# A planned order for eight cores: tokens and context early in the DMA queue, one bf16 store per unit, more zero products

## The chip, the cores and the metric

The kernel runs on all 8 cores of one Trainium2 chip. Each core has its own 256 tokens (two tiles of 128 rows) and all of the weights; no core talks to another. The metric is the device time in microseconds of the slowest of the eight cores.

## The reference

The input `x` has 32 sequences of 64 tokens with 512 values, and `ctx` the same shape. Four blocks follow one another, and each adds to `x`:

```python
x = x + tanh(g_xattn[0]) * autocorrelation(layernorm(x), ctx, ctx)
x = x + tanh(g_ffn[0])   * low_rank_experts(layernorm(x), A, B, Wq, keys)
x = x + tanh(g_xattn[1]) * attention(layernorm(x), ctx, Wq, Wk, Wv, Wo)
x = x + tanh(g_ffn[1])   * ffn_fp8(layernorm(x), W0, bias0, W1, bias1)
```

- The first block correlates queries and keys by Fourier transforms of length 64, keeps the 8 largest lags of each channel, takes their softmax, and adds up the values shifted by these lags. Its work here is a chain of small products with tables of sines and cosines.
- The second gates 64 experts of rank 8 by the 16 largest router scores.
- The third is attention with 16 heads of 96 over 128 keys and values (context and own rows) in 4 groups.
- The fourth is a feed-forward layer of width 1792 whose inputs, hidden values and weights are rounded to fp8 in chunks of 128. Each chunk is scaled by its largest absolute value over 448 (which is at least 0.0001 over 448) and scaled back.

## The kernel before

Five engines run five instruction lists that are written out by hand, line by line, as a planner would emit them (`block.sync`, `gpsimd`, `tensor`, `scalar` and `vector`, from L1254 on). Every engine works through its list in that order, and semaphores tie the lists together: a step whose wait isn't met blocks all that stands behind it on its engine. All DMAs are issued by SyncE, in one list as well.

The work has two threads that are woven together.

**The model's thread** goes through the blocks tile by tile, `t` = 0 and 1: `mix` (autocorrelation), `moe` (experts), `attn` and `ffn`. In `mix`, VectorE normalises the tokens to `q_n` (L223), TensorE takes the spectra of the context (`spectra_k`, L368) and of the queries (`spectrum_q`, L376), ScalarE copies the latter (`q_hat`), VectorE multiplies them (`products`, L468), and TensorE goes back to lags (`correlate`, L387). VectorE finds the 8 largest values and marks them (`top_find`, `top_mark`, L482 and L488), ScalarE takes exponentials, and VectorE weighs them (`top_weigh`, L496 to L503). TensorE turns the weights (`turn`, L424) and takes their spectrum (`of_w`, L396), `wide` (L406) gives the spectrum of the values, `wide_products` (L476) multiplies, and `back` (L413) transforms back. `update` (L510) adds the result to the tokens `xs`. In `moe` the last large step of VectorE is `weigh` (L634). In `attn`, `queries` (L726), `of_context` and `of_rows` (L734, L740), `score` (L773), `turn_p` (L792), `attend` (L811) and the output product in twelve chunks (`output`, L784) are TensorE's; `largest` (L904) is VectorE's first step behind the scores, and `attn_dve.update` (L919) its last. ScalarE takes `attended` out of PSUM. In `ffn`, VectorE rounds the input in `rounded_x` (L1110 to L1122; semaphore `ffn_xq` counts 9 steps per tile, of which the sixth is L1112), TensorE turns it (`turn_x`, L975), multiplies with the first weights (`up`, L996), turns the rounded hidden values (`turn_d`, L1009) and multiplies with the second weights (`down`, L1021).

**The weights' thread** (`prep`) rounds the two fp8 weight matrices on the chip, in 14 units of 128 x 1024 values, over the first 150 us. For each unit `raw` loads it; VectorE takes the largest value of each chunk (`scales`, L269 to L276, which ends with a transpose of these values into `u_row`); ScalarE divides (`scaled`, L284, eight instructions); VectorE finds the powers of two (`powers`, L298 and L301) and adds (`added`, L307); GpSimd subtracts (`rounded`, L313); TensorE turns the unit into bank 7 (`turn`, L325); VectorE multiplies by the largest values (`turned`, L333) and writes `w01`. For this last step the largest values must lie along the free dimension of every partition. So `store_largest` (L1192) stores them to DRAM, in four DMAs of 1 KB, and `spread_largest` (L1198) reads them back broadcast to all 128 partitions, 4 KB in each, into the place in `w01` where the result will be. The rings are short: three units raw, two scaled.

`warm` (L1176) is a helper that waits for a semaphore and then multiplies a 128 x 128 block of zeros by 512 columns of zeros, `products` times, into a bank that is free. Nothing reads the result; it keeps TensorE busy. Before the change it stands at the very start (nine products), and from L1478 on, in the last tile's feed-forward layer.

## Time and profile before

| | us |
|---|---|
| median of 3 runs | 200.66 |
| lowest and highest run | 199.67 and 220.71 |
| the profiled execution | 199.74 |
| its span on the slowest core (core 0) | 197.0 |
| its spans over the 8 cores | 193.6 to 197.0 |

The profile is of one execution. The span runs from the first to the last instruction of a core, and the 2.74 us between it and the execution's own time lie around it. TensorE is busy for 173.1 us of the span, VectorE for 154.1, ScalarE for 121.9, GpSimd for 37.8.

### The profile page before, as it was taken

What the parts mean: (1) busy time and instruction counts of PE and PEld (TensorE: products, weight loads), DVE (VectorE), ACT (ScalarE), POOL (GpSimd) and SP (SyncE); (2) the same over time, 40 slices, a digit from 0 to 9 for tenths busy, and PEclk for the clock granted to TensorE, in tenths of its full rate; (3) what the DMA queues carried; (4) which work ended last, traced back from release to release, by engine and by line L of the source; (5) the groups of instructions that cost most, each with busy time, mean ns of one, the idle gap of its engine ahead of it and who ended that gap; (6) DMA issues with size and microseconds to landing.
All of it is one profiled execution on the core that took longest, in us unless ns stands there. A gap on an engine that the chain in (4) does not pass through costs nothing.

```text
span 197.0 us, 3027 instructions; the slowest of 8 cores (193.6 to 197.0 us)
## 1 busy us (share of the span) xinstructions
PE 173.1 (88%) x931; PEld 111.8 (57%) x931; DVE 154.1 (78%) x353; ACT 121.9 (62%) x378; POOL 37.8 (19%) x39
## 2 busy tenths in 40 slices
PE   7199383989999999999999999799968999999982
PEld 2125270336444499697987999655644455645551
DVE  2778959788997799894899998699873388946981
ACT  2416627525419128666995899997394599437971
POOL 1063004011241144162004443140410000100000
PEclk9859755599999999999999999999996999999999
DMA  6975788953069801767399926260000000000002
GB/s 119 286 201 90 201 215 219 340 151 105 1 208 282 307 7 42 176 168 209 58 159 269 387 95 214 9 205 5 0 2 0 0 0 0 3 0 0 0 2 106
DMA packets 12691, 23.85 MB, mean 121 GB/s; under 512 B 2306, under 2 KB 2563, under 8 KB 12676
## 3 DMA queue, kind: packets, MB, share of 16 engines
q1 hardware_dynamic: 12676, 23.67, 43.6%
q8 instruction: 7, 0.11, 0.2%
q14 instruction: 8, 0.07, 0.1%
HBM read 23.08 MB, written 0.58 MB: 120 GB/s over the span
## 4 chain that ended last, share of the span: by engine, by line
PE 59%; DVE 19%; ACT 12%; issue 4%; DMA 3%; POOL 2%; SPq 0%; ACTq 0%; DVEq 0%; POOLq 0%
PE bank L784 12%; PE bank L734 6%; PE bank L726 5%; PE bank L996 4%; ACT u_scaled L284 4%; PE bank L773 4%; DVE u_largest L269 3%; PE bank L387 3%; DMA u_raw<-in_W 3%; PE bank L740 3%; PE bank L406 2%; PE bank L413 2%; PE bank L559 2%; PE bank L325 2%; DVE u_scaled L307 2%
## 5 line engine op out<-in xcount | busy, mean ns | idle before, releaser
L313 POOL TENSOR_TENSOR u_power<-u_scaled,u_power 128x1024 bf16<-128x1024 f32 x14 | 29.9, 2134 | 76.8 <-DVE u_scaled L307 76.8
L284 ACT ACTIVATE u_scaled<-u_raw,prep_small 128x128 f32<-128x128 bf16 x112 | 34.9, 393 | 10.5 <-DVE prep_small L275 6.8
L784 PE MATMUL bank<-wo,a_o 128*128 128x512 f32 x48 | 24.0, 635 | 2.2 <-ACT a_o L869 2.2
L726 PE MATMUL bank<-a_nT,wqkv 128*128 128x128 f32 x192 | 22.6, 276 | 0.0
L726 PEld LDWEIGHTS bank<-a_nT,wqkv 128*128 128x128 f32 x192 | 22.1, 192 | 0.6 <-issue 0.5
L269 DVE TENSOR_REDUCE u_largest<-u_raw 128x8 f32<-128x1024 bf16 x14 | 17.0, 1212 | 5.2 <-DMA u_raw<-in_W 5.2
L333 DVE SCALAR_TENSOR_TENSOR w<-w,bank 128x1024 fp32r<-128x1024 f32 x14 | 17.0, 1215 | 0.9 <-DMA w<-unit_largest 0.8
L307 DVE TENSOR_TENSOR u_scaled<-u_scaled,u_power 128x1024 f32<-128x1024 f32 x14 | 17.1, 1219 | 0.1
L784 PEld LDWEIGHTS bank<-wo,a_o 128*128 128x128 f32 x48 | 8.7, 196 | 10.0 <-issue 7.7
L1176 PE MATMUL bank<-zeros 128*128 128x512 bf16 x45 | 13.4, 432 | 1.0 <-POOL zeros L1318 1.0
L1134 DVE TENSOR_REDUCE small<-f_act 128x4 f32<-128x512 bf16 (+1 forms) x8 | 4.9, 616 | 10.5 <-ACT f_act L1048 10.5
L229 POOL TENSOR_TENSOR rstd<-mv,eps_power 128x1 f32<-128x1 f32 x8 | 2.7, 336 | 54.0 <-DVE mv L217 54.0
L325 PEld LDWEIGHTS bank<-ident_bf,u_power 128*128 128x128 bf16 x112 | 7.6, 101 | 8.5 <-POOL u_power L313 5.0
L325 PE MATMUL bank<-ident_bf,u_power 128*128 128x128 bf16 x112 | 9.0, 226 | 3.4 <-POOL u_power L313 3.4
L856 ACT ACTIVATE a_p<-bank,a_bias 128x128 f32<-128x128 f32 x32 | 11.3, 387 | 0.1
L298 DVE TENSOR_SCALAR u_power<-u_scaled 128x1024 uint16<-128x1024 uint16 x14 | 9.3, 666 | 0.4 <-ACT u_scaled L284 0.4
L1079 ACT ACTIVATE f_scaled<-f_act,small 128x128 f32<-128x128 bf16 x28 | 8.9, 391 | 0.2 <-DVE small L1140 0.2
L1068 ACT ACTIVATE f_diag<-ident_sb,small 128x128 fp32r<-128x128 f32 x28 | 8.9, 391 | 0.0
L387 PE MATMUL bank<-tab,prod 128*128 128x64 f32 x32 | 5.7, 351 | 3.6 <-DVE prod L468 3.6
L773 PE MATMUL bank<-a_k,a_q 96*128 96x128 f32 x64 | 7.7, 278 | 1.2 <-ACT a_q L834 1.2
L996 PE MATMUL bank<-w,f_xT 128*128 128x512 f32 (+1 forms) x32 | 8.7, 392 | 0.0
L904 DVE TENSOR_REDUCE a_max<-bank 128x4 f32<-128x512 f32 x8 | 5.5, 689 | 3.9 <-PE bank L773 3.9
(151 smaller groups left out, 342.8 us busy)
## 6 DMA issues: line engine op xcount, KB each, us to landing
w<-unit_largest SPq DMA_DIRECT2D x14, 512.0 KB, 6.2
u_raw<-in_W SPq DMA_DIRECT2D x14, 256.0 KB, 5.4
wqkv<-in_Wqkv SPq DMA_DIRECT2D x1, 3072.0 KB, 14.2
wo<-in_Wo SPq DMA_DIRECT2D x1, 3072.0 KB, 19.1
wqkv<-in_Wqkv SPq DMA_DIRECT2D x1, 1536.0 KB, 9.8
low_a<-in_A SPq DMA_DIRECT2D x1, 1024.0 KB, 15.7
low_b<-in_B SPq DMA_DIRECT2D x1, 1024.0 KB, 18.1
unit_largest<-u_row SPq DMA_DIRECT2D x56, 1.0 KB
```

What stands on the lines that cost most here:

```text
L269: dve.tensor_reduce(u_abs[:, r, :], u_raw[:, r, :, :], AX.X, ALU.max, apply_absolute_value=True)\
L284: last = act.activation(u_scaled[:, u % SCALED, c, :], u_raw[:, r, c, :], ACT.Copy, scale=u_inv[:, r, c:c + 1])
L307: dve.tensor_tensor(part, part, u_power[:, u % RING, :, :], ALU.add).then_inc(prep_sum, 1)
L313: pool.tensor_tensor(power, u_scaled[:, u % SCALED, :, :], power, ALU.subtract).then_inc(prep_q, 1)
L325: last = pe.transpose(bank[7][:, :].bitcast(BF16)[:, k * P:(k + 1) * P], u_power[:, u % RING, k, :], ident_bf)
L333: dve.scalar_tensor_tensor(out=w01[:, :, u, :], in0=w01[:, :, u, :].bitcast(F32), scalar=LEAST, in1=bank[7][:, :].bitcast(BF16).rearrange( ...
L726: last = pe.matmul(bank[m][:, g * P:(g + 1) * P], wqkv[:, c, block], a_nT[:, t, c, :], start=(c == 0), stop=(c == KD - 1))
L734: last = pe.matmul(to[:, m * P:(m + 1) * P], wqkv[:, c, block], source(c), start=(c == 0), stop=(c == KD - 1))
L773: last = pe.matmul(bank[j][:, i * P:(i + 1) * P], a_q[0:HD, b, h:h + 2, :], a_k[0:HD, t, h // GROUP, b * P:(b + 1) * P], start=True, stop= ...
L784: last = pe.matmul(bank[4][:, :], a_o[:, k, :, :], wo[:, k, :], start=(k == 0), stop=(k == WO_CHUNKS - 1))
L996: last = pe.matmul(bank[g][:, 0:(b - a) * P].rearrange("p (u n) -> p u n", n=P), f_xT[:, c, :], w0[:, a:b, c * P:(c + 1) * P], start=False ...
L1176: pe.matmul(bank[free][:, :].rearrange("p (k c) -> p k c", c=P), zeros, zeros.unsqueeze(1).broadcast_to([P, 4, P]), start=True, stop=True)
```

## The change

The program computes the same function. There are four edits.

1. The largest values are kept in bf16 (`u_largest`, `u_row`, `unit_largest`), and the scratch tensor in DRAM has 32 rows for a unit in place of 8. One DMA stores a unit's values (8 KB, of which the first 8 rows are read again) where there were four.
2. `spread_largest` reads bf16: 2 KB in each partition, into the half of `w01` that belongs to the second matrix, and `turned` reads it from there.
3. All five lists have a new order. In SyncE's, the first tokens follow the first raw unit, and the first context (`mixed`, and `context`, its transposed copy) comes ahead of the second tokens.
4. The calls of `warm` are new: 89 products in place of 45. There are 16 at the start and 39 more in the first two blocks, many of them tied to the stages that TensorE waits for, four ahead of the second tile's output, and the others in the last tile's feed-forward layer in new places.

```diff
-        u_largest = take("u_largest", [P, 3, BLOCK])
-        u_row = take("u_row", [P, 3, BLOCK])
+        u_largest = take("u_largest", [P, 3, BLOCK], BF16)
+        u_row = take("u_row", [P, 3, BLOCK], BF16)
...
-        unit_largest = nc.dram_tensor("unit_largest", (KF, 2 * KD, P), F32, kind="Internal").ap()
+        unit_largest = nc.dram_tensor("unit_largest", (KF, BLOCK, P), BF16, kind="Internal").ap()
...
-                dve.scalar_tensor_tensor(out=w01[:, :, u, :], in0=w01[:, :, u, :].bitcast(F32), scalar=LEAST,
+                dve.scalar_tensor_tensor(out=w01[:, :, u, :], in0=w01[:, 1, u, :].bitcast(BF16).rearrange("p (h c) -> p h c", h=2), scalar=LEAST,
...
                 sp.wait_ge(prep_scale, 4 * u + 4)
-                for b in range(P // BLOCK):
-                    sp.dma_start(unit_largest[u][:, b * BLOCK:(b + 1) * BLOCK],
-                                 u_row[b * BLOCK:b * BLOCK + 2 * KD, u % RING, :]).then_inc(largest_stored[u % RING], 16)
+                sp.dma_start(unit_largest[u].rearrange("k (b c) -> b k c", c=BLOCK),
+                             u_row[:, u % RING, :]).then_inc(largest_stored[u % RING], 16)
...
-                sp.dma_start(w01[:, :, u, :].bitcast(F32),
-                             unit_largest[u].rearrange("(h k) p -> h (k p)", h=2).unsqueeze(0).broadcast_to([P, 2, D]))\
+                sp.dma_start(w01[:, 1, u, :].bitcast(BF16),
+                             unit_largest[u][0:2 * KD, :].rearrange("k p -> (k p)").unsqueeze(0).broadcast_to([P, 2 * D]))\
                   .then_inc(largest_spread[u], 16)
...
             load.raw(sp, 0)
+            load.tokens(sp, 0)
+            load.raw(sp, 1)
             load.first_tables(sp)
-            load.raw(sp, 1)
-            load.tokens(sp, 0)
             load.mixed(sp, 0)
+            load.context(sp, 0)
             load.tokens(sp, 1)
...
-            warm(pe, zeros_ready, 1, 3, 9)
+            warm(pe, zeros_ready, 1, 3, 16)
             mix_pe.spectra_k(pe, 0)
+            warm(pe, zeros_ready, 1, 6, 3)
+            warm(pe, prep_power, 2, 6, 1)
             mix_pe.spectrum_q(pe, 0)
...
             attn_pe.attend(pe, 1, 0)
+            warm(pe, ffn_xq, 6, 0, 4)
+            attn_pe.output(pe, 1, 0)
```

The following pieces are from the instruction lists of both kernels; `x4` counts equal instructions in a row.

TensorE, the start of the list before: `q_n` are the normalised tokens, `tab` the tables, `prod` the products of spectra, `weight` and `wT` the weights of the lags, and `zeros` marks the zero products.

```order
L1176 MATMUL bank<-zeros 128x512 x9
L368 MATMUL bank<-ctx_sb,tab 128x512 x2
L376 MATMUL bank<-q_n,tab 128x512 x2
L406 MATMUL bank<-ctx_sb,tab 128x512 x2
L387 MATMUL bank<-tab,prod 128x64 x8
L368 MATMUL bank<-ctx_sb,tab 128x512 x2
L376 MATMUL bank<-q_n,tab 128x512 x2
L325 MATMUL bank<-ident_bf,u_power 128x128 x8
L387 MATMUL bank<-tab,prod 128x64 x8
L424 MATMUL bank<-ident_sb,weight 128x128 x4
L396 MATMUL bank<-wT,tab 128x512 x2
```

The same place in the list of the changed kernel:

```order
L387 MATMUL bank<-tab,prod 128x64 x8
L325 MATMUL bank<-ident_bf,u_power 128x128 x8
L368 MATMUL bank<-ctx_sb,tab 128x512 x2
L376 MATMUL bank<-q_n,tab 128x512 x2
L1176 MATMUL bank<-zeros 128x512 x14
L424 MATMUL bank<-ident_sb,weight 128x128 x4
L1176 MATMUL bank<-zeros 128x512 x2
L396 MATMUL bank<-wT,tab 128x512 x2
L387 MATMUL bank<-tab,prod 128x64 x8
L1176 MATMUL bank<-zeros 128x512 x5
```

The second `correlate` (L387) now stands behind the first tile's `turn` and `of_w` (L424, L396), and zero products stand where TensorE waits for the other engines.

VectorE, from the first tile's powers of unit 1 to the first use of `w_hat`, before:

```order
L298 TENSOR_SCALAR u_power<-u_scaled 128x1024
L301 TENSOR_SCALAR u_power<-u_power 128x1024
L468 TENSOR_TENSOR prod<-q_hat,bank 128x512 x2
L496 SCALAR_TENSOR_TENSOR weight<-left,power 128x512
L499 TENSOR_REDUCE total<-weight 128x8
L501 RECIPROCAL inverse<-total 128x8
L503 TENSOR_TENSOR weight<-weight,inverse 128x512
L482 MAX largest<-corr 128x8 x8
L484 TENSOR_SCALAR below<-largest 128x8
L488 MATCH_REPLACE left<-largest,corr 128x64 x8
L307 TENSOR_TENSOR u_scaled<-u_scaled,u_power 128x1024
```

And in the changed kernel:

```order
L298 TENSOR_SCALAR u_power<-u_scaled 128x1024
L301 TENSOR_SCALAR u_power<-u_power 128x1024
L496 SCALAR_TENSOR_TENSOR weight<-left,power 128x512
L499 TENSOR_REDUCE total<-weight 128x8
L501 RECIPROCAL inverse<-total 128x8
L503 TENSOR_TENSOR weight<-weight,inverse 128x512
L468 TENSOR_TENSOR prod<-q_hat,bank 128x512 x2
L307 TENSOR_TENSOR u_scaled<-u_scaled,u_power 128x1024
```

The second tile's products (L468) moved from ahead of the first tile's weighing to behind it; the second tile's search (L482) moved behind the first `wide_products`.

TensorE, around the second tile's `attend` (L811) and first `output` chunks (L784), as the difference of the lists:

```order
 L811 MATMUL bank<-a_pT,a_v 96x256 x8
-L325 MATMUL bank<-ident_bf,u_power 128x128 x8
-L784 MATMUL bank<-wo,a_o 128x512 x2
+L1176 MATMUL bank<-zeros 128x512 x4
+L784 MATMUL bank<-wo,a_o 128x512
 L975 MATMUL bank<-f_xdiag,f_xq 128x128 x4
 L784 MATMUL bank<-wo,a_o 128x512
```

The last unit's turn (L325) has gone from here to behind the first `up`, and four zero products, which wait for `ffn_xq` to reach 6, stand ahead of the output.

## Rows read from the trace of the kernel before

**Rows 1.** The page's heading, its busy times, and the granted clock in 40 slices of 4.9 us

```profile
span 197.0 us, 3027 instructions; the slowest of 8 cores (193.6 to 197.0 us)
...
PE 173.1 (88%) x931; PEld 111.8 (57%) x931; DVE 154.1 (78%) x353; ACT 121.9 (62%) x378; POOL 37.8 (19%) x39
...
PEclk9859755599999999999999999999996999999999
```

**Rows 2.** The view of the cores: span and mean granted clock

```profile
core 0: 197.0 us, clock 0.929
...
core 4: 194.9 us, clock 0.963
```

**Rows 3.** TensorE's timeline, 0 to 28 us: start, duration, line, operation, count, idle before it

```profile
0.99 4.02 PE L1176 MATMUL bank<-zeros 128*128 128x512 bf16 x9 [0.99 <-POOL zeros L1318]
9.36 2.08 PE L368 MATMUL bank<-ctx_sb,tab 64*128 64x512 f32 x4 [4.35 <-DMA ctx_sb<-in_ctx]
11.70 2.08 PE L376 MATMUL bank<-q_n,tab 64*128 64x512 f32 x4 [0.27 <-DVE q_n L223]
...
15.77 2.00 PE L387 MATMUL bank<-tab,prod 128*128 128x64 f32 x16 [0.28 <-DVE prod L468]
...
18.66 1.02 PE L376 MATMUL bank<-q_n,tab 64*128 64x512 f32 x4
...
23.59 3.67 PE L387 MATMUL bank<-tab,prod 128*128 128x64 f32 x16 [3.36 <-DVE prod L468]
```

**Rows 4.** VectorE's timeline, 8 to 41 us, same columns

```profile
8.70 0.69 DVE L215 BATCH_NORM_STATS2 stats<-xs 128x6 f32<-128x512 f32 x1
...
11.10 0.55 DVE L223 TENSOR_SCALAR q_n<-xs,mv,rstd 128x512 f32<-128x512 f32 x1 [0.45 <-POOL rstd L231]
...
23.46 0.68 DVE L496 SCALAR_TENSOR_TENSOR weight<-left,power 128x512 f32<-128x512 f32 x1
...
37.33 1.28 DVE L476 TENSOR_TENSOR wprod<-w_hat,bank 128x512 f32<-128x512 f32 x2 [1.36 <-PE bank L406]
...
40.82 0.74 DVE L510 SCALAR_TENSOR_TENSOR xs<-bank,gates,xs 128x512 f32<-128x512 f32 x1
```

**Rows 5.** VectorE's timeline, 71 to 168 us

```profile
71.02 0.75 DVE L634 SCALAR_TENSOR_TENSOR m_zg<-bank,m_sum,m_gate 128x512 f32<-128x512 f32 x1
...
94.38 0.69 DVE L904 TENSOR_REDUCE a_max<-bank 128x4 f32<-128x512 f32 x1 [2.58 <-PE bank L773]
...
146.02 0.43 DVE L1112 TENSOR_SCALAR f_xpower<-f_x 128x512 uint16<-128x512 uint16 x1
...
167.19 0.75 DVE L919 SCALAR_TENSOR_TENSOR xs<-bank,gates,xs 128x512 f32<-128x512 f32 x1 [0.47 <-PE bank L784]
```

**Rows 6.** TensorE's timeline around the second tile's output, core 0

```profile
142.01 3.67 PE L811 MATMUL bank<-a_pT,a_v 128*96 128x256 f32 x16
...
148.34 3.51 PE L784 MATMUL bank<-wo,a_o 128*128 128x512 f32 x4 [2.21 <-ACT a_o L869]
...
172.08 2.55 PE L1176 MATMUL bank<-zeros 128*128 128x512 bf16 x11
```

**Rows 7.** The output's first chunks on core 4

```profile
147.86 1.98 PE L784 MATMUL bank<-wo,a_o 128*128 128x512 f32 x4 [2.23 <-ACT a_o L869]
```

**Rows 8.** Groups by form: line, operation, count, busy us, mean ns

```profile
L307 DVE TENSOR_TENSOR u_scaled<-u_scaled,u_power 128x1024 f32<-128x1024 f32 x14 | 17.1, 1219 | 0.1
L333 DVE SCALAR_TENSOR_TENSOR w<-w,bank 128x1024 fp32r<-128x1024 f32 x14 | 17.0, 1215 | 0.9 <-DMA w<-unit_largest 0.8
...
L298 DVE TENSOR_SCALAR u_power<-u_scaled 128x1024 uint16<-128x1024 uint16 x14 | 9.3, 666 | 0.4 <-ACT u_scaled L284 0.4
```

**Rows 9.** DMA issues: count, KB each, median us from issue to landing

```profile
w<-unit_largest SPq DMA_DIRECT2D x14, 512.0 KB, 6.2
...
unit_largest<-u_row SPq DMA_DIRECT2D x56, 1.0 KB
```

**Rows 10.** Waits of the DMA queue's own engine: total us, times, longest

```profile
SPq L1198 <- DMA unit_largest<-u_row: 11.8, 8, 5.5
```

More of the change, by code:

```diff
@@ L1266, in _ @@
             load.store_largest(sp, 1)
-            load.gate_values(sp)
+            load.spread_largest(sp, 0)
+            load.experts_a(sp)
+            load.spread_largest(sp, 1)
             load.raw(sp, 3)
-            load.context(sp, 0)
-            load.router_keys(sp)
-            load.spread_largest(sp, 0)
+            load.experts_b(sp)
+            load.raw(sp, 4)
             load.store_largest(sp, 2)
-            load.raw(sp, 4)
+            load.raw(sp, 5)
+            load.context(sp, 1)
@@ L1427, in _ @@
             attn_pe.score(pe, 1, 1)
+            prep.turn(pe, 9)
             attn_pe.score(pe, 1, 2)
@@ L1447, in _ @@
             attn_pe.turn_p(pe, 1, 3)
+            prep.turn(pe, 12)
             attn_pe.attend(pe, 1, 1)
@@ L1460, in _ @@
             ffn_pe.up(pe, 0, 3)
+            attn_pe.output(pe, 1, 2)
             attn_pe.output(pe, 1, 3)
@@ L1665, in _ @@
             mix_dve.wide_products(dve, 0, 0)
-            prep.scales(dve, 3)
+            mix_dve.top_find(dve, 1)
+            mix_dve.top_mark(dve, 1)
             mix_dve.wide_products(dve, 0, 1)
@@ L1713, in _ @@
             prep.powers(dve, 8)
-            prep.turned(dve, 6)
-            attn_dve.weights(dve, 0, 2)
-            prep.added(dve, 8)
-            prep.turned(dve, 7)
-            prep.scales(dve, 10)
-            prep.powers(dve, 9)
+            prep.added(dve, 8)
+            prep.turned(dve, 5)
+            prep.scales(dve, 10)
+            attn_dve.weights(dve, 0, 2)
+            prep.powers(dve, 9)
+            prep.added(dve, 9)
+            prep.turned(dve, 6)
+            prep.scales(dve, 11)
             attn_dve.weights(dve, 0, 3)
-            prep.added(dve, 9)
-            prep.turned(dve, 8)
-            prep.scales(dve, 11)
             prep.powers(dve, 10)
             prep.added(dve, 10)
-            prep.turned(dve, 9)
+            prep.turned(dve, 7)
             prep.scales(dve, 12)
@@ L1729, in _ @@
             prep.added(dve, 11)
+            prep.turned(dve, 8)
             prep.scales(dve, 13)
-            prep.powers(dve, 12)
-            attn_dve.largest(dve, 1, 0)
-            attn_dve.largest(dve, 1, 1)
-            prep.added(dve, 12)
-            prep.turned(dve, 10)
-            attn_dve.largest(dve, 1, 2)
+            attn_dve.largest(dve, 1, 0)
+            prep.turned(dve, 9)
+            attn_dve.largest(dve, 1, 1)
+            attn_dve.largest(dve, 1, 2)
+            prep.turned(dve, 10)
+            prep.powers(dve, 12)
             attn_dve.largest(dve, 1, 3)
             attn_dve.weights(dve, 1, 0)
-            prep.turned(dve, 11)
             attn_dve.weights(dve, 1, 1)
-            prep.powers(dve, 13)
             attn_dve.weights(dve, 1, 2)
             attn_dve.weights(dve, 1, 3)
+            prep.added(dve, 12)
+            prep.turned(dve, 11)
+            attn_dve.update(dve, 0)
+            statistics(dve, "ffn", 0)
+            prep.powers(dve, 13)
+            ffn_dve.scales_x(dve, 0)
+            ffn_dve.rounded_x(dve, 0)
             prep.added(dve, 13)
             prep.turned(dve, 12)
-            attn_dve.update(dve, 0)
-            statistics(dve, "ffn", 0)
-            ffn_dve.scales_x(dve, 0)
-            ffn_dve.rounded_x(dve, 0)
             prep.turned(dve, 13)
```

320 lines of the change are left out of this document (163 added, 157 removed).

## The prediction

> **What bounds the kernel now.** I read the page first. TensorE is busy for 173.1 of 197.0 us, VectorE for 154.1, and the granted clock is full in most slices, but at five to nine tenths in the second to eighth, and at six in one late slice [rows 1]. So TensorE carries the time wherever it has work, and there are two places where its clock is low. Then the cores: the slowest is core 0, with the lowest mean clock; core 4 ends 2.1 us earlier [rows 2].
>
> TensorE's timeline shows what the first 40 us are: not work but a chain through four engines. It waits 4.35 us for the context and then for `q_n`; the first `correlate` starts at 15.77, and the second at 23.59 after another 3.36 us of waiting [rows 3]. The durations tell the clock. Four instructions of `spectrum_q` take 2.08 us at 11.70 and 1.02 us at 18.66; `correlate` takes 2.00 and then 3.67 us. Both pairs are 1.2 GHz against 2.4 GHz. The page's clock row is wrong in its first slice: the nine zero products at 0.99 take 0.43 us each, the step of 512 columns at 1.2 GHz, though full clock is written there.
>
> VectorE's timeline gives the same stretch as milestones: the tokens' statistics wait until 8.70 behind the second raw unit, `q_n` is done at 11.65, the first weighing starts at 23.46, the second pair of wide products waits 1.36 us for TensorE, and the first tile's residual is written at 41.56 (40.82 + 0.74) [rows 4]. From there to 145 us TensorE hardly pauses. VectorE's later milestones are: the second tile's gate at 71.77, the first scores at 94.38 after 2.58 us of waiting, the rounding's sixth step at 146.45, and the second tile's update at 167.19 [rows 5]. The tail from 167.19 to the end of the span, 29.8 us, is a chain of single steps.
>
> The other low clock is at 148.34: after `attend` and a gap of 2.21 us, two chunks of the output take 3.51 us on core 0 [rows 6], but 1.98 us on core 4 [rows 7]. Not every core falls there.
>
> **The change part by part.** I walked the new lists with the old durations.
>
> *Start.* With the tokens second in the queue, the statistics no longer stand behind unit 1's scales. But `q_n` still stands behind unit 1's scales and unit 0's powers on VectorE, so it ends at about 10.8, not 11.65. The context is the fifth transfer in both lists, with the same bytes ahead, so `spectra_k` stays at 9.4. Sixteen products last to between 6.5 us (if the clock rises after the ninth) and 8.0 us (16 x 0.43 + 0.99), so TensorE is idle for 1.4 to 2.9 us before the context in place of 4.35, and I take the clock as full from there. `spectrum_q` then needs 1.02, and `correlate` starts at 14.3 (the statistics of tile 1 now stand ahead of the products): 1.5 us gained.
>
> *First tile.* The second tile's products (1.28 us, as the pair at 37.33 [rows 4]) go behind the weighing, so the weighing that started at 23.46 starts at 20.8: 2.6 us. Zero products fill the waits up to `turn`. The lags' spectrum then comes before the second `correlate`, at 24.8, and that `correlate` at full clock needs 2.0 us in place of 3.67. The pair of wide products at 37.33 starts at 31.3: 6.0 us. The second weighing and the residual behind it take as long as before: residual at 35.7 in place of 41.56, **5.8 us gained**. Of this about 3 us are clock (1.06 on `spectrum_q`, 1.67 on `correlate`, some on `wide`), the rest is order.
>
> *Through the experts.* TensorE reaches the first tile's attention, all other work counted equal, 4.9 us earlier (the 5.8, less 0.9 of new waits for VectorE's normalising and gate). VectorE ends the second gate at 65.2 in place of 71.77, but has one unit less behind it (one reduce 1.2 and its small steps 0.5, powers 1.15, add 1.2, turned 1.2: 5.25, the long ones by [rows 8], where powers are 0.67 and a second pass). So VectorE is only 1.25 us ahead. Its slack of 2.58 us at the scores [rows 5] covers a part.
>
> *Attention.* The first scores begin at 88.9, but the second tile's context values now stand between the second and third of them, and VectorE ends them 1.5 us earlier than before. Until the next scores VectorE has one unit's powers and turned less to do (2.3 us), and ScalarE holds back unit 13. ScalarE sets the pace there, with about 31.6 us of work from the first exponential to the next tile's. The first `output` starts 4.2 us earlier and `attend` ends 3.7 us earlier than the 145.68 of before (142.01 + 3.67, [rows 6]): **3.7 us**. So 2.1 of the first 5.8 are lost on the way.
>
> *Clock at the second output.* Four zero products wait for the sixth rounding step. That step hangs on the first tile's output and moves with it, from 146.45 to 142.3; the output's operands move with `attend`, from 148.34 to 144.6; so they lie in the gap. Queued behind that wait are the output, `turn_x` and all of `up`, so if VectorE were later than 144.6, each us would be one on the path. They keep 2.4 GHz: two chunks in 1.98 rather than 3.51 us [rows 6, 7], and with the turn that follows it 1.5 to 1.8. With the last unit's turn moved behind the first `up`, the update comes at 162.0 in place of 167.19: **5.2 us in all**.
>
> *Tail.* 29.8 us stay. Its products change place, but VectorE and ScalarE set it; eleven zero products cost 2.55 us at most [rows 6], in gaps. I take 0, bounds -0.7 (a chunk of `down` behind `turn_x`) and +0.7.
>
> *Stores and spreads.* The spread is half of 512 KB, landing 6.2 us in the middle; 56 issues become 14 [rows 9]. VectorE waited 0.8 us for a spread in all [rows 8], SyncE 11.8 us for stores [rows 10]. I take 0, between a gain of 0.8 and a loss: a store is now 128 rows of 64 B where four had 32 of 128 B, and if its wait grew to twice 11.8 us over 14 units, a raw unit would come 0.8 us later, each time with slack. The Trainium skill, "DMA: Bandwidth & Descriptors", Specifications, speaks against this edit: rows under 512 B are read, modified and written. By that rule the stores would be slower, and the sum would lie near the 0.8 us of loss; this trace has no landing time for them. `turned` keeps its 1.2 us [rows 8]: its operand shrinks, but its output has as many elements. The ends are 0.55 us less for each (the pass over bf16 of L298 needs 0.67) and 0.2 more, and I take 0, the value of its own row.
>
> The Trainium skill's "TensorE: Matmul & The Clock Gate", Part 1, says that the throttled clock is the default and activity releases it. The 0.43 us products in the first slice agree, against the page's clock row [rows 1, 3]. If the row were right, the seven added products would give nothing; by the rule they may.
>
> The sum: span 197.0 - 5.2 = 191.8. With the 2.74 us around it that is **194.5 us** against this execution's 199.74, and 3.1% under the median of 200.66. Core 4, which gains no clock at 148, would end at 194.9 - 3.7 = 191.2, so core 0 or one like it stays the slowest.
>
> **The rivals.**
>
> *VectorE is the bound (27%).* It is busy 154.1 us and I find it only 1.25 us ahead after the experts. If the slack at the scores isn't there, because `turned` and `powers` now come in denser blocks ahead of `largest`, only 1.25 us and the clock's 1.5 reach the end: 199.74 - 2.75 = 197.0. Against it: 2.58 us of waiting at 94.38 [rows 5].
>
> *The early gain is passed on whole (12%).* ScalarE's unit 13 behind the exponentials, and no loss on the way: 5.8 + 1.75 = 7.5, so 192.2. Against it is VectorE's missing unit.
>
> *The zero products don't lift the clock (4%).* They are short bursts of 2 to 4 with waits between; if the clock still falls from 22 to 39 us, only the order's part stays of the early gain, and with it 199.74 - 1.2 = 198.5. For it speaks that nine products at the start lifted nothing by 9.36 [rows 3]; against it the tail, where such bursts go with a full clock from 172 us on [rows 1, 6].
>
> *Slower (5%).* The products are queued in order ahead of real work. At 1.2 GHz each costs 0.43 us, and some 18 stand straight on the chain before the first residual (four ahead of `correlate`, two ahead of `of_w`, five ahead of unit 1's turn, seven around the second tile's): 7.7 us, where at 2.4 GHz it is 0.22 each, half hidden. With the clock low the order's 2 to 3 us stay, so 199.74 + 7.7 - 2.5 - 1.5 = 203.4. It decides as soon as more than about 12 of them aren't in a wait and the clock hasn't risen by 25 us.
>
> **How the numbers follow.** Forecast 52%, own range 192.8 to 196.4. The range 191.8 to 198.6 takes in the larger gain in part and VectorE as bound, and leaves out the slower case. A difference of 2% is about what a measurement of this kernel can tell from none, and it lies near 196.5. Faster: most of the forecast (0.47), the larger gain (0.12), a little of VectorE's case (0.03). Same: the rest of these and the low clock. Slower: the last rival and a little more, 0.05.
>
> **What would show it.** Right: `spectrum_q` for tile 0 in about 1.0 us; granted clock 1.00 from 10 to 45 us; the first residual at 35.7, and the second `correlate` in 2.0 us behind `of_w`; the second gate at about 65; `attend` of tile 1 ending at 142; two output chunks in under 2 us on all cores; the update at 162; a tail of 29.8. Wrong: the residual later than 38, a wait of the zero products at `ffn_xq` that ends after the output's operands, VectorE without a gap at the scores, or a store whose wait blocks SyncE's raw units.

## The result, and the profile after

The changed kernel is faster: **0.968 of the kernel before, 95% interval 0.960 to 0.976**, 193.9 us (192.7 to 194.05) where the kernel before takes 199.5 to 200.7. Its profiled execution took 192.70 us, with a span of 190.9. (In three of its six executions two cores, 4 and 5 or 6 and 7, ran at a lower granted clock and ended at 206 to 208 us while the others stayed at 190 to 192; such executions are left out of every ratio, the table below says none where that leaves a kernel without an interval, and a row that is read from one die alone names its cores.)

The page of the changed kernel, cut to the rows that answer [rows 1] (span, busy times, granted clock in slices of 4.8 us), then the view of the cores for [rows 2]:

```profile
span 190.9 us, 3074 instructions; the slowest of 8 cores (189.5 to 190.9 us)
...
PE 177.4 (93%) x975; PEld 110.9 (58%) x975; DVE 151.2 (79%) x353; ACT 121.1 (63%) x378; POOL 36.9 (19%) x39
...
PEclk9999999999999999999999999999999999999999
```

```profile
core 0: 190.9 us, clock 1.000
...
core 4: 190.2 us, clock 0.997
```

On core 0 TensorE is busy 4.3 us longer and the span is 6.1 us shorter. The clock row has no hole left, and the cores lie within 1.4 us of each other where they had lain within 3.4. TensorE's timeline on core 0, for [rows 3]:

```profile
0.99 6.38 PE L1176 MATMUL bank<-zeros 128*128 128x512 bf16 x16 [0.99 <-POOL zeros L1318]
8.99 1.13 PE L368 MATMUL bank<-ctx_sb,tab 64*128 64x512 f32 x4 [1.63 <-DMA ctx_sb<-in_ctx]
10.06 1.04 PE L1176 MATMUL bank<-zeros 128*128 128x512 bf16 x4
11.02 1.13 PE L376 MATMUL bank<-q_n,tab 64*128 64x512 f32 x4
...
14.14 2.00 PE L387 MATMUL bank<-tab,prod 128*128 128x64 f32 x16
...
19.53 3.40 PE L1176 MATMUL bank<-zeros 128*128 128x512 bf16 x12 [0.29 <-DVE left L488]
...
25.46 2.00 PE L387 MATMUL bank<-tab,prod 128*128 128x64 f32 x16
```

Where TensorE had idled, zero products now stand, and every real step behind them takes its full-clock time: four of `spectra_k` 1.13 us (2.08 before), four of `spectrum_q` 1.13 (2.08), the second `correlate` 2.00 (3.67). VectorE's milestones, for [rows 4] and [rows 5]:

```profile
9.68 0.54 DVE L223 TENSOR_SCALAR q_n<-xs,mv,rstd 128x512 f32<-128x512 f32 x1
...
20.64 0.69 DVE L496 SCALAR_TENSOR_TENSOR weight<-left,power 128x512 f32<-128x512 f32 x1
...
30.97 1.27 DVE L476 TENSOR_TENSOR wprod<-w_hat,bank 128x512 f32<-128x512 f32 x2
...
34.45 0.74 DVE L510 SCALAR_TENSOR_TENSOR xs<-bank,gates,xs 128x512 f32<-128x512 f32 x1
...
63.80 0.75 DVE L634 SCALAR_TENSOR_TENSOR m_zg<-bank,m_sum,m_gate 128x512 f32<-128x512 f32 x1 [0.61 <-PE bank L559]
...
83.66 0.55 DVE L223 TENSOR_SCALAR a_n<-xs,mv,rstd 128x512 f32<-128x512 f32 x1 [2.27 <-POOL rstd L231]
...
91.11 0.69 DVE L904 TENSOR_REDUCE a_max<-bank 128x4 f32<-128x512 f32 x1
...
94.59 0.69 DVE L904 TENSOR_REDUCE a_max<-bank 128x4 f32<-128x512 f32 x1 [2.58 <-PE bank L773]
...
161.64 0.75 DVE L919 SCALAR_TENSOR_TENSOR xs<-bank,gates,xs 128x512 f32<-128x512 f32 x1 [0.41 <-PE bank L784]
```

The gain over before grows and shrinks along the way: 6.4 us at the first residual, 7.2 at the second gate, then less at the scores, and 5.55 at the second update. The wait of 2.58 us at the scores is still there, but now between the second and the third of them, and the wait for the deviation from POOL ahead of `a_n` is 2.27 us, where it was 1.00 before. Around the second output, for [rows 6]:

```profile
137.70 3.65 PE L811 MATMUL bank<-a_pT,a_v 128*96 128x256 f32 x16
141.93 1.04 PE L1176 MATMUL bank<-zeros 128*128 128x512 bf16 x4 [0.58 <-DVE f_xpower L1112]
144.01 1.13 PE L784 MATMUL bank<-wo,a_o 128*128 128x512 f32 x2 [1.04 <-ACT a_o L869]
145.36 0.63 PE L975 MATMUL bank<-f_xdiag,f_xq 128*128 128x128 f32 x4 [0.22 <-issue]
145.83 1.07 PE L784 MATMUL bank<-wo,a_o 128*128 128x512 f32 x2
```

The four products lie inside the gap, whose rest of 1.04 us ends with the operands from ScalarE, and the two chunks take 1.13 and 1.07. The DMA rows for [rows 9], and the DMA queue's own wait for [rows 10]:

```profile
w<-unit_largest SPq DMA_DIRECT2D x14, 256.0 KB, 7.9
```

```profile
SPq L1197 <- DMA unit_largest<-u_row: 13.8, 6, 6.2
```

The median landing of the spread, with half the bytes, is 1.7 us longer than the 6.2 us of before [rows 9], and the queue waits 2.0 us more for stores. Whether that costs anything, an experiment has to say.

### The profile page after: what moved, and what is told of

It is laid out like the page before. It is cut to its first block, busy times and chain, and to the rows that moved or that the text cites. A ratio compares the mean times of both kernels' runs of the same rounds, so it can differ in the third digit from the quotient of the medians.

```text
span 190.9 us, 3074 instructions; the slowest of 8 cores (189.5 to 190.9 us)
## 1 busy us (share of the span) xinstructions
PE 177.4 (93%) x975; PEld 110.9 (58%) x975; DVE 151.2 (79%) x353; ACT 121.1 (63%) x378; POOL 36.9 (19%) x39
## 2 busy tenths in 40 slices
DMA packets 11851, 20.24 MB, mean 106 GB/s; under 512 B 3258, under 2 KB 3515, under 8 KB 11836
## 4 chain that ended last, share of the span: by engine, by line
PE 59%; ACT 11%; DVE 10%; issue 3%
PE bank L784 11%; PE bank L726 9%; PE bank L734 4%; PE bank L740 4%; ACT u_scaled L284 4%; PE bank L559 4%; PE bank L579 4%; PE bank L996 3%; PE bank L325 3%; PE bank L811 2%; PE bank L773 2%; ACT a_o L891 2%; PE bank L792 2%; PE bank L413 2%; ACT a_o L869 2%
## 5 line engine op out<-in xcount | busy, mean ns | idle before, releaser
L313 POOL TENSOR_TENSOR u_power<-u_scaled,u_power 128x1024 bf16<-128x1024 f32 x14 | 29.8, 2130 | 91.1 <-DVE u_scaled L307 91.1
L284 ACT ACTIVATE u_scaled<-u_raw,prep_small 128x128 f32<-128x128 bf16 x112 | 34.7, 391 | 12.2 <-DVE prep_small L275 7.5
L1176 PE MATMUL bank<-zeros 128*128 128x512 bf16 x89 | 26.8, 419 | 2.6 <-POOL zeros L1318 1.0
L784 PE MATMUL bank<-wo,a_o 128*128 128x512 f32 x48 | 22.2, 601 | 1.1 <-ACT a_o L869 1.0
L333 DVE SCALAR_TENSOR_TENSOR w<-w,bank 128x1024 fp32r<-128x1024 bf16 x14 | 17.0, 1217 | 4.9 <-PE bank L325 4.6
L269 DVE TENSOR_REDUCE u_largest<-u_raw 128x8 bf16<-128x1024 bf16 x14 | 16.9, 1211 | 4.5 <-DMA u_raw<-in_W 4.5
L1176 PEld LDWEIGHTS bank<-zeros 128*128 128x128 bf16 x89 | 7.6, 106 | 20.7 <-issue 9.4
L784 PEld LDWEIGHTS bank<-wo,a_o 128*128 128x128 f32 x48 | 8.6, 190 | 9.9 <-issue 8.1
L325 PE MATMUL bank<-ident_bf,u_power 128*128 128x128 bf16 x112 | 8.5, 219 | 0.8 <-ACT a_k L840 0.7
L773 PEld LDWEIGHTS bank<-a_k,a_q 96*128 96x128 f32 x64 | 7.7, 192 | 2.6 <-ACT a_q L834 1.3
L325 PEld LDWEIGHTS bank<-ident_bf,u_power 128*128 128x128 bf16 x112 | 7.2, 98 | 3.2 <-issue 2.8
L229 POOL TENSOR_TENSOR rstd<-mv,eps_power 128x1 f32<-128x1 f32 x8 | 1.9, 235 | 35.1 <-DVE mv L217 35.1
```

What stands on the lines that cost most here:

```text
L269: dve.tensor_reduce(u_abs[:, r, :], u_raw[:, r, :, :], AX.X, ALU.max, apply_absolute_value=True)\
L284: last = act.activation(u_scaled[:, u % SCALED, c, :], u_raw[:, r, c, :], ACT.Copy, scale=u_inv[:, r, c:c + 1])
L313: pool.tensor_tensor(power, u_scaled[:, u % SCALED, :, :], power, ALU.subtract).then_inc(prep_q, 1)
L325: last = pe.transpose(bank[7][:, :].bitcast(BF16)[:, k * P:(k + 1) * P], u_power[:, u % RING, k, :], ident_bf)
L333: dve.scalar_tensor_tensor(out=w01[:, :, u, :], in0=w01[:, 1, u, :].bitcast(BF16).rearrange("p (h c) -> p h c", h=2), scalar=LEAST, in1=ba ...
L773: last = pe.matmul(bank[j][:, i * P:(i + 1) * P], a_q[0:HD, b, h:h + 2, :], a_k[0:HD, t, h // GROUP, b * P:(b + 1) * P], start=True, stop= ...
```

## The experiments

Twelve experiments ran, on three chips in batches of four: e1 to e4, e5 to e8, and e9 to e12. Two of them repeat the kernel before (e9) and the changed one (e10). A kernel is best compared with one of its own chip: e4 differs from the changed kernel only in its stores, has its spans, and serves for e1, e2 and e3; e10 serves for e11 and e12. The changed kernel never ran on the second chip, so e6, e7 and e8 have only the kernel before beside them. The rows "before" and "changed" are from the pair of the result. The milestones below are medians over the cores (first to last in brackets), each of one profiled execution: the start of the first residual (L510) and of the second gate (L634), and the spans.

| kernel | first residual | second gate | span | ratio to before, 95% |
|---|---|---|---|---|
| before | 39.7 (38.4-40.8) | 69.9 | 194.9 (193.6-197.0) | 1 |
| order, queue, store alone (e8) | 37.5 (37.3-38.6) | 67.1 | 196.2 (194.9-196.7) | 0.994 (0.990-0.999) |
| without the 39 (e1), cores 0-3 | 36.6 (36.4-37.8) | 65.9 | 192.9 (192.7-194.1) | none |
| 9 at the start, with the 39 (e7) | 36.1 (35.6-37.3) | 65.5 | 194.0 (193.4-195.8) | 0.988 (0.979-0.997) |
| zeros in the old order (e2), cores 0-3 | 37.2 (36.5-39.5) | 67.2 | 193.1 (191.1-193.9) | 0.979 (0.971-0.987) |
| old head of the queue (e3), cores 0-3 | 35.8 (35.1-38.3) | 65.1 | 192.2 (191.5-194.5) | none |
| four f32 stores (e4), cores 0-3 | 34.3 (34.1-36.6) | 63.7 | 190.7 (190.6-192.9) | none |
| changed | 33.8 (33.3-34.5) | 63.2 | 190.2 (189.5-190.9) | 0.968 (0.960-0.976) |
| changed, again (e10) | 34.1 (33.4-34.7) | 63.6 | 190.8 (190.1-191.4) | 0.971 (0.965-0.976) |
| without the four (e11) | 34.3 (33.7-36.2) | 63.7 | 193.6 (190.7-194.1) | none |
| the 39 doubled (e12) | 37.8 (37.2-39.9) | 68.2 | 195.6 (194.6-197.4) | 0.998 (0.995-1.001) |

**e1: without the 39 zero products.** My theory was the prediction's: about half of the first 6 us is clock. Rival: the order does it alone.

```
-            warm(pe, zeros_ready, 1, 6, 3)
-            warm(pe, prep_power, 2, 6, 1)
             mix_pe.spectrum_q(pe, 0)
-            warm(pe, zeros_ready, 1, 6, 2)
...
```

> The changed kernel without the 39 zero products in the first two blocks; the 16 at the start and all later ones stay. My theory (about half of the early gain is clock): the granted clock falls again between about 21 and 38 us, the second correlate takes about 3.6 us in place of 2.0, the first residual comes at about 37.5 to 38.5 us in place of 35.2, and the kernel is 2 to 3 us slower than the changed one (ratio to the kernel before about 0.98). If the order alone made the gain: the residual stays at 35.2 and the ratio at 0.968. If the products cost what they save: faster than the changed kernel.

Measured: the span's median over cores 0 to 3 is 192.9, 2.7 us above the changed kernel's and 2.2 above e4's on the same cores and chip. On core 0 the gap comes back, and behind it the low clock:

```profile
23.31 1.11 PE L424 MATMUL bank<-ident_sb,weight 128*128 128x128 f32 x4 [4.55 <-DVE weight L503]
25.10 2.08 PE L396 MATMUL bank<-wT,tab 64*128 64x512 f32 x4 [0.68 <-ACT wT L436]
27.11 3.68 PE L387 MATMUL bank<-tab,prod 128*128 128x64 f32 x16
```

After 4.55 us without work, `of_w` takes 2.08 where it takes 1.13, and `correlate` 3.68 where it takes 2.00: 2.6 us in two steps, both on the chain. The theory holds: the order alone doesn't keep the gain.

**e8: the order, the queue and the store alone**, that is e1 with nine products at the start.

```
-            warm(pe, zeros_ready, 1, 3, 16)
+            warm(pe, zeros_ready, 1, 3, 9)
```

> The changed kernel with before's 9 zero products at the start and without the 39 others: the new order, the queue's new head and the new store alone. Theory (parts add up): 2 us of the 5 to 6 at the first residual are order and queue, so the residual comes at 37.5 to 39.5 on core 0 (41.56 before, 34.45 with all zeros) and the time is 195 to 198 where before's is 200. Rival (the order does nothing without the clock): the residual at 40.5 to 41.6 and before's time within 1 us.

Measured: the first residual is 2.2 us earlier, as the theory says, but the time is 0.994 of before, 1.1 us, where I had expected 2 to 5. Of the 2.8 us at the second gate well under half is left at the end. A part went to clock levels between the two that this chip showed (below, at e9). Another part has a place: the two updates (L919) lie 24.6 us apart in before on cores whose clock stays up, and 25.9 in the new order on such cores, 1.3 us more (in e8 itself 26.5 to 27.2, with the lower levels in them). The chain of the work that ended last tells where, on core 4, before and then changed:

```profile
140.32 1.31 PE bank L792 x12
```

```profile
134.97 1.64 PE bank L792 x15
136.61 0.45 PE bank L325 x8
...
147.55 0.46 PE bank L325 x8
```

Two turns of weight units (L325), 0.9 us, now stand in TensorE's chain between the updates. In before the one turn there lay in the gap in which TensorE waits for ScalarE. Three more turns of `turn_p` (L792) are 0.3. That is the price of the order, paid in the changed kernel too. The four zero products have no part in it: the distance is the same 25.9 on the core of e11 that does without them and keeps its clock.

**e2: the zero products in the old order.** Before's program with 16 products at the start and 29 more in the first block's waits (81 zero products in its trace, 45 in before's). Queue, stores and all other places are before's, so it has none of the four ahead of the second output.

```
-            warm(pe, zeros_ready, 1, 3, 9)
+            warm(pe, zeros_ready, 1, 3, 16)
             mix_pe.spectra_k(pe, 0)
+            warm(pe, zeros_ready, 1, 6, 3)
+            warm(pe, prep_power, 2, 6, 1)
...
```

> The kernel before, its order and its stores, with 16 zero products at the start and 27 more in the first block at the places where TensorE waits. My theory: the granted clock stays full from 9 to 40 us, the second correlate takes 2.0 us in place of 3.67, the residual comes at about 38.5 us in place of 41.6, and the span is 2 to 3 us shorter, unless VectorE takes it back before the scores (ratio to the kernel before about 0.987). If the order alone made the gain: ratio 1.00.

Measured: 0.979, 4 us, more than the 0.987 that I expected, which lies at the edge of the interval. By the ratios the zeros alone bring about two thirds of the whole change (between 40 and 90%, by the interval of 0.971 to 0.987):

```profile
22.31 2.00 PE L387 MATMUL bank<-tab,prod 128*128 128x64 f32 x16 [0.61 <-DVE prod L468]
...
36.51 0.74 DVE L510 SCALAR_TENSOR_TENSOR xs<-bank,gates,xs 128x512 f32<-128x512 f32 x1
```

The second `correlate` waits 0.61 us where it waited 3.36, since all ahead of it was faster too, and the residual comes at 36.51 on core 0, 4.3 us before 40.82 [rows 3, 4]. I had counted only the steps whose slow duration stood in the rows that I quoted; the full clock also shortened `spectra_k`, `of_w` and `turn` between them.

The same runs show what the order and the new stores are worth once the clock is full, and it is almost nothing. Core 1 of this trace has a mean clock of 1.000. Its first residual and its second update, and then those of the changed kernel's core 1:

```profile
36.85 0.74 DVE L510 SCALAR_TENSOR_TENSOR xs<-bank,gates,xs 128x512 f32<-128x512 f32 x1
...
161.28 0.75 DVE L919 SCALAR_TENSOR_TENSOR xs<-bank,gates,xs 128x512 f32<-128x512 f32 x1 [0.47 <-PE bank L784]
```

```profile
34.10 0.74 DVE L510 SCALAR_TENSOR_TENSOR xs<-bank,gates,xs 128x512 f32<-128x512 f32 x1
...
161.07 0.75 DVE L919 SCALAR_TENSOR_TENSOR xs<-bank,gates,xs 128x512 f32<-128x512 f32 x1 [0.41 <-PE bank L784]
```

The 2.75 us by which the new order leads at the residual are 0.2 at the second update, and the spans are 191.1 and 190.4. Over all executions, the cores with a mean clock of at least 0.998 end at 190.1 to 191.5 us here (7 of them, median 190.6) and at 189.7 to 191.2 in the changed kernel (27, median 190.4). What sets e2 apart from the changed kernel is, as far as the trace shows it, how many cores keep their clock. Cores 2, 3 and 6 missed it at the start, cores 0, 2 and 6 lost it ahead of the second output, where e2 has no zero products, and cores 4 to 7 show lower levels from 70 us on, as they do in other kernels on this chip. Whether e2 with four products there would equal the changed kernel wasn't tried.

**e7: 9 instead of 16 products at the start**, the 39 kept.

> The changed kernel with 9 zero products in place of 16 ahead of the first spectrum; the other 39 stay. Theory: the zeros end at 4.0 instead of 7.4, TensorE is idle about 5 us before the first spectrum (L368), which then takes 1.7 to 2.1 us instead of 1.13, and the spectrum of the queries (L376) 1.0 to 2.0; the first residual (L510, 34.45) comes 0.8 to 1.8 us later, and the time is 0 to 1.5 us above the changed kernel's. Rival: the 39 others lift the clock by themselves from the first spectrum on, and no row of VectorE moves by over 0.3 us.

Measured: the first residual is 2.3 us later than in the changed kernel on the other chip (expected 0.8 to 1.8). One core in detail:

```profile
0.99 3.50 PE L1176 MATMUL bank<-zeros 128*128 128x512 bf16 x9 [0.99 <-POOL zeros L1318]
8.33 2.08 PE L368 MATMUL bank<-ctx_sb,tab 64*128 64x512 f32 x4 [3.85 <-DMA ctx_sb<-in_ctx]
10.34 1.89 PE L1176 MATMUL bank<-zeros 128*128 128x512 bf16 x4
12.16 2.05 PE L376 MATMUL bank<-q_n,tab 64*128 64x512 f32 x4
```

This is the place where my slower rival was right in kind: at 1.2 GHz the four zero products between the spectra take 1.89 us, not 1.04, and `spectrum_q` starts behind them at 12.16 where it starts at 10.05 in e8, which has none. Seven more products at the start, which fall into TensorE's wait for the context, decide whether the next four help or stand in the way.

**e3: the changed kernel with the old head of the DMA queue.**

```
-load.raw(0), tokens(0), raw(1), first_tables, mixed(0), context(0), ...
+load.raw(0), first_tables, raw(1), tokens(0), mixed(0), tokens(1), ...
```

The lines are shortened; the first store also goes ahead of the third raw unit again, as before.

> The changed kernel with the head of the DMA queue as before (tables, second raw unit, then tokens; the turned context behind the second context). My theory: the tokens' statistics slip behind unit 1's raw data, q_n by 0 to 0.5 us, and the time by at most 0.5 us, as q_n stands behind unit 1's scales on VectorE in any case. If the queue's order made the start: q_n 1 us or more later and the kernel 1 us or more slower than the changed one.

Measured: the first residual is 1.5 us later than e4's on the same cores, 2 us later than the changed kernel's. I had expected at most 0.5. The statistics start at 8.12 on core 0, and `spectrum_q` at 12.20 in place of 11.02, while TensorE idles 1.12 us ahead of a zero product tied to unit 1's powers. The cause is in VectorE's list. In before, unit 1's scales stand ahead of the tokens' statistics and run while the tokens are on their way. In the new list the statistics stand first, and with the tokens late VectorE waits 2.77 us for them with the scales, the powers and `q_n` behind. `q_n` starts at 11.60, later than the 11.10 of before [rows 4]. So e3 prices a list that waits for the wrong transfer: queue and list belong together, and what the new head of the queue is worth by itself no run shows.

**e4: the changed kernel with before's store** (f32, four stores of 32 rows a unit, spreads of 512 KB).

```
-                sp.dma_start(unit_largest[u].rearrange("k (b c) -> b k c", c=BLOCK),
-                             u_row[:, u % RING, :]).then_inc(largest_stored[u % RING], 16)
+                for b in range(P // BLOCK):
+                    sp.dma_start(unit_largest[u][:, b * BLOCK:(b + 1) * BLOCK],
+                                 u_row[b * BLOCK:b * BLOCK + 2 * KD, u % RING, :]).then_inc(...)
```

> The changed kernel with the stores and spreads of before (f32, four stores per unit, 4 KB per partition). My theory: within 0.8 us of the changed kernel, either way; VectorE waits less than 1 us for spreads; ratio to the kernel before 0.965 to 0.972. If the smaller spread was worth something: 1 us slower or more, with waits for the spread at turned in the profile. If the rows of 64 B cost something: faster than the changed kernel, and SyncE's waits for stores are shorter.

Measured: spans of 190.6 to 190.8 on three of the four cores (on the fourth `spectra_k` missed the full clock, 192.9), where the changed kernel's are 190.2 to 190.9. The new store and spread move nothing that these spans show: 3.6 MB less traffic (23.85 to 20.24 MB), 42 issues fewer, a median landing of 7.9 us (7.1 in e4) and 13.8 us of the queue's waits for stores (10.7 in e4), all beside other work. Of the 1.7 us by which the landing grew over before, about half is there with the old stores too.

**e5 and e11: without the four products ahead of the second output.**

```
-            warm(pe, ffn_xq, 6, 0, 4)
```

> The changed kernel without the four zero products that wait for ffn_xq 6, in TensorE's gap ahead of the second output product. Theory (clock): TensorE is idle from the end of the mask step (about 142) to 144.0 and nothing keeps the clock; the first output products (L784) then take 1.6 to 2.0 us on the cores whose clock falls instead of 1.07 to 1.13, and VectorE's update(1) (L919, 161.6 in the changed kernel) comes 1 to 1.8 us later there: a time 0 to 1.8 us above the changed kernel's. Rival: the gap alone doesn't cost the clock, L784 stays at 1.1 and the time is that of the changed kernel within 0.5 us.

The profiled execution of e5 took 349 us with mean granted clocks of 0.56 to 0.66 on six cores and shows nothing of this. The ratio of e5 is 0.996 (0.993 to 0.9997), against 0.988 for e6 and e7 on that chip. The same kernel ran once more, as e11.

> The changed kernel without the four zero products that wait for ffn_xq 6, once more, since its first trace was of a run in which all clocks were down. Theory: L784 of the second output product takes 1.6 to 2.0 us on those cores whose clock falls, and L919's second comes 1 to 1.8 us later against the end of attention (L891) than in the changed kernel; the slowest core's span 0.5 to 1.8 us longer. Rival: no difference over 0.5 us.

Measured: seven of eight cores lost their clock there, the last one kept it. Core 0 first, then core 7, the same stretch:

```profile
144.10 1.12 PE L784 MATMUL bank<-wo,a_o 128*128 128x512 f32 x2 [2.61 <-ACT a_o L869]
...
146.34 2.02 PE L784 MATMUL bank<-wo,a_o 128*128 128x512 f32 x2
...
148.81 2.08 PE L996 MATMUL bank<-w,f_xT 128*128 128x512 f32 x4
```

```profile
143.78 1.12 PE L784 MATMUL bank<-wo,a_o 128*128 128x512 f32 x2 [2.67 <-ACT a_o L869]
...
145.60 1.07 PE L784 MATMUL bank<-wo,a_o 128*128 128x512 f32 x2
...
146.92 1.20 PE L996 MATMUL bank<-w,f_xT 128*128 128x512 f32 x4
```

Gaps of 2.61 and 2.67 us, and one core falls. The distance of the two updates is 25.9 us on core 7 and up to 29.6 (core 0), where the low clock lasts into `up` (2.08 us for four products, 1.20 on core 7). The gaps are longer than the 2.2 us of before, as the last unit's turn no longer stands in them. I had priced the four products at 1.8 us at most; they are worth 2.8 us in the median span (against e10), and 3.7 on one core. The products cost 1.04 us of time in which TensorE had nothing to do.

**e12: the 39 doubled.** Each is 0.21 us at the full clock.

> The changed kernel with each of the 39 new zero products twice (78; the 16 at the start stay). A product is 0.21 us at the full clock, so 8.3 us more of TensorE's time between 7 and 56 us, of which about 3 us of idle time is left to hide them up to the first residual. Theory (the products only just fit their gaps): the first residual (L510) comes 3 to 5 us later than in the changed kernel and the time is 2.5 to 5 us longer, which undoes half of the gain or more. Rival (waits for VectorE hide them): under 1 us.

Measured against e10: the first residual 3.7 us later, the span 4.8 us longer. The ratio is 0.998, so the whole gain is gone. One row shows why:

```profile
19.96 6.24 PE L1176 MATMUL bank<-zeros 128*128 128x512 bf16 x28
26.03 0.60 PE L424 MATMUL bank<-ident_sb,weight 128*128 128x128 f32 x4
```

In the changed kernel 14 products (0.59 and 3.40 us) had filled VectorE's weighing; 28 take 6.24 us, and `turn` of the lags' weights goes out at 26.03 in place of 23.07. The waits tie each burst to a stage, but a burst longer than the stage holds TensorE's queue.

**e6: an attempt at a faster kernel.** The second context values behind all four first score products.

```
             attn_pe.score(pe, 0, 1)
-            attn_pe.of_context(pe, 1, 1)
             attn_pe.score(pe, 0, 2)
             attn_pe.score(pe, 0, 3)
-            prep.turn(pe, 5)
+            attn_pe.of_context(pe, 1, 1)
             attn_pe.of_rows(pe, 1, 0)
+            prep.turn(pe, 5)
```

> The changed kernel with the product of the second context values placed behind all four first score products on TensorE and its ScalarE copy one place later. In the changed kernel VectorE waits 2.58 us at 94.6 for the score product behind those values. Theory A (ScalarE paces attention from the first exponential on): the first scores end 2.6 us earlier, ScalarE's exponentials start at the same time or up to 1 us earlier, and the time falls by 0 to 1 us. Rival B (VectorE's chain carries it): the time falls by about 2.5 us.

Measured: 0.988 (0.980 to 0.996) of before on its chip, with mean clocks of 0.97 to 0.985 on the cores. Without the changed kernel on that chip, the time can't say whether it gained. In the trace the wait of 2.58 us is gone and another has come:

```profile
93.41 0.69 DVE L904 TENSOR_REDUCE a_max<-bank 128x4 f32<-128x512 f32 x1
...
99.19 0.69 DVE L298 TENSOR_SCALAR u_power<-u_scaled 128x1024 uint16<-128x1024 uint16 x1 [2.72 <-PE bank L325]
```

The last score is reduced at 93.41 in place of 95.48, and VectorE then waits 2.72 us for the turn that I had moved back. ScalarE's exponentials take 38.8 us from the first to the last start in the changed kernel (91.1 to 129.9) and 39.2 here (91.7 to 130.9). So the stretch got no shorter, which speaks against theory B. Theory A isn't shown by it, as VectorE's wait only changed its place.

**e9 and e10: before and changed once more, on a third chip.** In e6, e7 and e8 stretches appeared with a granted clock between the two levels (on the first chip, cores 4 to 7 had shown such stretches in e1 to e4). From the windows of e7 (columns: window, length, busy time and count of PE, PEld, DVE, ACT, POOL, granted clock, DMA), core 3 and core 4:

```profile
140.00:152.00 12.00, 10.15 (x47) 5.66 (x45) 7.69 (x14) 7.68 (x23) 2.88 (x2) 0.98 0.00 1
```

```profile
140.00:152.00 12.00, 10.92 (x43) 5.91 (x42) 7.08 (x14) 7.17 (x22) 2.55 (x2) 0.81 0.00 1
```

> The kernel before, unchanged, traced on the chip of this batch. Theory (the chip's power): in the runs of e6, e7 and e8 pairs of cores showed a granted clock of 0.81 to 0.97 for stretches between 40 and 160 us, which neither the kernel before nor the changed one showed in their first traces. If that comes with the chip, before shows such stretches here too, and about as many, and its time stays at 200. Rival: only kernels whose TensorE is busier (fewer or shorter gaps early) are held back, so before has few or none of them in its trace.

> The changed kernel, unchanged, on the chip of this batch. Theory (the chip's power): where stretches at 0.81 to 0.97 appear, each pair of cores loses 1 to 4 us against the spans of 189.5 to 190.9 of its first trace, and the ratio to before comes out at 0.975 to 0.99 in place of 0.968. Rival: it has no such stretches and the ratio is 0.965 to 0.972 again.

Measured: on the third chip four of before's cores show 0.91 once (90 to 100 us), and four of the changed kernel's show 0.96 once or twice (40 to 60 us, and 120 to 140 on two of them). Both have some, so it isn't the changed kernel's alone; the cores with one or two of them end at most 1.3 us behind the others in e10, and the ratio is 0.971 (0.965 to 0.976), as the rival had it. New zero products aren't needed for it: e8, with none in the first two blocks, shows 0.81 on four cores of the second chip. How much is the chip's and how much the kernel's stays open. What the changed kernel would be on the second chip wasn't tried.

In e7 all four cores of a die stood at 0.81 at once. The Trainium skill, "TensorE: Matmul & The Clock Gate", Part 1, tells of a current limit that takes a whole die to 13/16 of the clock (0.8125) once three of its cores run dense matrix products. The 0.81 agrees in size and in being die-wide. The Trainium skill also advises, in the same place, to budget this level for sustained dense products on all cores. The changed kernel's first trace doesn't bear that out: TensorE is busy for 93% of core 0's span, and the mean clocks of the eight cores are 0.995 to 1.000.

## Why the prediction was right, point by point

*Start.* `q_n` at 10.22 (said 10.8), the zeros' end at 7.4 and the gap of 1.63 us (said 6.5 to 8.0 and 1.4 to 2.9), first `correlate` at 14.14 (14.3). The clock was full behind it on all eight cores, as assumed. But the sixteen don't ensure that: in e1 to e4, e11 and e12 one to three of the eight cores missed it with the same sixteen, and their first residual is 1 to 3 us later. With nine (e7), the residual is 2.3 us later.

*First tile.* Residual at 35.19 (said 35.7; 6.4 us gained, said 5.8). **The split inside this term was wrong**: "about 3 us are clock, the rest is order". e8 puts order, queue and store at 2.2 us and e2 the zeros at 2.5 in the median and 4.3 on core 0. Together that is 4.7 of the median's 5.9. The parts don't add: in the new order the seven more at the start bring 0.9 us alone (e8 to e1), the 39 bring 1.4 alone (e8 to e7), and both 3.7. And the part that is order doesn't reach the end: at the full clock the lead of 2.75 us at the residual is 0.2 at the second update (e2). The sum let 2.1 of the 5.8 us get lost on the way and so came out, but it didn't say that it is the order's share that is lost. It took the order for a lasting part of the gain, and that is the step in which the account failed.

*Through the experts and attention.* Second gate at 64.55 (said 65.2), scores reduced 1.58 us earlier by their starts (97.06 to 95.48; said 1.5, while the first two come 4 us earlier), `attend` at 141.35 (said 142.0). The early gain shrank about as I said, so neither the rival in which it is passed on whole (192.2) nor VectorE as the bound (197.0) came. That it is VectorE's missing unit that took it back wasn't isolated by a run: what is shown is that the last score is reduced later in the new order (95.14 on core 1) than in e2's old one (92.82), though the residual comes earlier. ScalarE's pace behind it is argued, too (e6).

*Second output.* Products in the gap and both chunks at full clock, as said. **The term left something out.** It was 1.5 to 1.8 us. From the end of `attend` to the update core 0 took 21.5 us before, and core 4, which kept its clock, 19.8, so the fall cost 1.7, as said. But in the new order both cores take 20.3: the order itself adds 0.5 in this stretch, most of it the unit's turn that now stands behind the first `up`. So core 0 gains 1.2 us here, and up to `attend` it gains 4.3 where I had 3.7. A loss left out and an early gain priced too low cancelled, and that part of the sum's good fit is luck. What the four products are worth in the new order I didn't see either: e11 gives 2.8 in the median, since there the fall also reaches `up` on most cores.

*Tail and sum.* 190.9 - 161.64 = 29.3 (said 29.8; every kernel of the new order has the 0.5 us). Span 190.9, said 191.8; time 192.7 to 194.05, said 194.5, mostly inside the forecast's own range of 192.8 to 196.4. Core 4 ends at 190.2 (said 191.2).

*Stores.* 0, as taken (e4). The loss at the other end of the bounds was worked out for waits of twice 11.8 us; they came to 13.8. By the rule of the Trainium skill, "DMA: Bandwidth & Descriptors", Specifications, rows under 512 B are read, modified and written, which spoke for the loss. e4 shows no price in the time; whether such rows are slower to write, no run here separates.

*The slower rival.* Wrong as a whole, for the clock rose; right in its mechanism, as e7 (1.89 us for four products on the chain) shows. e12 shows that products longer than their waits lose the full gain even at the full clock.

## What to carry to other kernels

A chain through several engines can be bound by TensorE's clock while TensorE idles: compare one shape's duration in two places before looking at shares of busy time. Zero products help where they end before the work behind them is ready; tie each burst to the stage that it waits out, no longer than that stage, and start with enough of them, since at 1.2 GHz each takes nearly twice as long and stands in the way. Try them in the old order first: here that alone brought most of the gain, and what a new order wins early can be gone by the end, so read a lead at several milestones. And look at every core: the time is the slowest one's, and a gap of the same length costs one core its clock and not its neighbour.

## What the runs showed of the hardware that was not expected

- The length of a gap doesn't decide alone. In e11, core 2 waited 2.31 us behind the sixteen products and ran `spectra_k` in 2.08; core 3 waited 2.62 and ran it in 1.13.
- The granted clock can read 1.00 over products that take twice their full-clock time: in e5 for a whole execution of 347 us on cores 0 and 1, in which one L784 takes 1.17 us in the middle where it takes 0.59 in before and in the changed kernel. The first 5 us before, with the nine zero products at 0.43 us each [rows 1, 3], were the same kind of case. The duration of a known shape is the test.
- A level of 0.81 appeared for 10 to 12 us on all four cores of a die, in e7 and e8 on the second chip; other stretches between the two levels came on two cores or on four, on all three chips.
